# The patch embedding multiplies in full single precision, without splitting into halves

## The edit

The embedding keeps weights and images in plain single precision. One product takes the place of three, so a group has 32 matmuls of 90 rows in place of 96 matmuls of 96 rows, and they read the loaded image itself. The image comes in three buffers of a whole group each, loaded in two transfers, and a buffer is loaded again when the products of its group are done. VectorE alone copies the transposed weights. The buffers of halves, the padding of rows 90 to 95 with zeros and their semaphores are gone, and the loops over groups are unrolled.

```diff
@@ -130,41 +130,31 @@
             sb = lambda name, shape, dt=F32: ctx.enter_context(nc.sbuf_tensor(name, shape, dt))
             sem = lambda name: self.semaphore(ctx, name)
             w_nat = sb("tok_w", [96, 2, CH * PATCH])
-            wT_high, wT_low = sb("tok_wT_high", [96, PATCH, C], F32R), sb("tok_wT_low", [96, PATCH, C], F32R)
+            wT = sb("tok_wT", [96, PATCH, C])
             bias = sb("tok_bias", [128, 2])
-            xs = [sb(f"x_half{a}", [96, HB, N * PATCH]) for a in range(2)]
-            high = [sb(f"x_high{i}", [96, GB, N * PATCH], F32R) for i in range(2)]
-            low = [sb(f"x_low{i}", [96, GB, N * PATCH], F32R) for i in range(2)]
+            SLOTS = 3
+            xs = [sb(f"x_group{i}", [96, GB, N * PATCH]) for i in range(SLOTS)]
             psT = [ctx.enter_context(nc.psum_tensor(f"tok_psT{i}", [128, 512], F32)) for i in range(2)]
             psY = [[ctx.enter_context(nc.psum_tensor(f"tok_y{i}{k}", [128, 512], F32)) for k in range(2)]
                    for i in range(2)]
             w_in, b_in = sem("tok_w_in"), sem("tok_b_in")
-            x_in = [sem(f"x_in{a}") for a in range(2)]
-            turned, wT_high_made, wT_made = sem("tok_turned"), sem("tok_wT_high_made"), sem("tok_wT_made")
-            wT_padded = sem("tok_wT_padded")
-            padded, const_made = sem("tok_padded"), sem("const_made")
-            high_made = [sem(f"x_high_made{i}") for i in range(2)]
-            low_made = [sem(f"x_low_made{i}") for i in range(2)]
-            split_done = [sem(f"x_split{a}") for a in range(2)]
-            y_done = [sem(f"y_done{i}") for i in range(2)]
-            y_kept_act = [sem(f"y_kept_act{i}") for i in range(2)]
-            y_kept_dve = [sem(f"y_kept_dve{i}") for i in range(2)]
+            x_in = [sem(f"x_in{i}") for i in range(SLOTS)]
+            turned, wT_made, const_made = sem("tok_turned"), sem("tok_wT_made"), sem("const_made")
+            y_done = [sem(f"y_done{k}") for k in range(2)]
+            y_kept_act, y_kept_dve = sem("y_kept_act"), sem("y_kept_dve")
             block = ctx.enter_context(nc.Block())
-            half = lambda a: slice(HB * a, HB * a + HB)

             @block.sync
             def _(sp):
                 sp.dma_start(w_nat[:, :, :], inp["L0_tok_W"].rearrange("(h e) f -> e h f", h=2)).then_inc(w_in, 16)
                 sp.dma_start(bias[0:CA, 0:1], inp["L0_tok_b"][0:CA].rearrange("(e a) -> e a", a=1)).then_inc(b_in, 16)
                 sp.dma_start(bias[0:CB, 1:2], inp["L0_tok_b"][CA:C].rearrange("(e a) -> e a", a=1)).then_inc(b_in, 16)
-                for a in range(2):
-                    sp.wait_ge(padded, a + 1)
-                    sp.dma_start(xs[a][0:CH, :, :], x_d[HB * a:HB * a + HB].rearrange("b c t -> c b t")).then_inc(x_in[a], 16)
-                with sp.Fori(0, G - 1) as g:
+                for g in range(G):
+                    if g >= SLOTS:
+                        sp.wait_ge(y_done[1], g - SLOTS + 1)
                     for a in range(2):
-                        sp.wait_ge(split_done[a], g + 1)
-                        sp.dma_start(xs[a][0:CH, :, :], x_d[bass.ds((g + 1) * GB + HB * a, HB)].rearrange("b c t -> c b t"))\
-                          .then_inc(x_in[a], 16)
+                        sp.dma_start(xs[g % SLOTS][0:CH, HB * a:HB * a + HB, :],
+                                     x_d[g * GB + HB * a:g * GB + HB * a + HB].rearrange("b c t -> c b t")).then_inc(x_in[g % SLOTS], 16)

             @block.gpsimd
             def _(pool):
@@ -183,96 +173,41 @@
                         mm = pe.transpose(psT[k % 2][0:CH, 96 * j:96 * j + 96], src, self.ident[0:96, 0:96])
                     mm.then_inc(turned, 1)
                 pe.wait_ge(wT_made, PATCH // 2)
-                for s in range(2):
-                    pe.sem_inc(y_done[s], 1)
-                with pe.Fori(0, G // 2) as i:
-                    for s in range(2):
-                        pe.wait_ge(low_made[s], i * 2 + 2)
-                        pe.wait_ge(y_kept_act[s], i + 1)
-                        pe.wait_ge(y_kept_dve[s], i + 1)
-                        parts = ((wT_high, low[s]), (wT_low, high[s]), (wT_high, high[s]))
-                        for n, (w, x) in enumerate(parts):
-                            for k in range(2):
-                                cols, rows = seg(k)
-                                for p in range(PATCH):
-                                    mm = pe.matmul(psY[s][k][0:rows, 0:GT], w[:, p, cols], x[:, :, p:N * PATCH:PATCH],
-                                                   start=(n == 0 and p == 0), stop=(n == 2 and p == PATCH - 1))
-                        mm.then_inc(y_done[s], 1)
-
-            def over_groups(eng, split, keep):
-
-                split(0, 0)
-                with eng.Fori(0, G // 2 - 1) as i:
-                    split(i, 1)
-                    keep(i, 0)
-                    split(i + 1, 0)
-                    keep(i, 1)
-                split(G // 2 - 1, 1)
-                keep(G // 2 - 1, 0)
-                keep(G // 2 - 1, 1)
-
-            two_weights = lambda w, k: w[0:CH, 2 * k:2 * k + 2, :].rearrange("c p e -> c (p e)")
+                for g in range(G):
+                    pe.wait_ge(x_in[g % SLOTS], 32 * (g // SLOTS) + 32)
+                    if g >= 2:
+                        pe.wait_ge(y_kept_act, g - 1)
+                        pe.wait_ge(y_kept_dve, g - 1)
+                    for k in range(2):
+                        cols, rows = seg(k)
+                        for p in range(PATCH):
+                            mm = pe.matmul(psY[g % 2][k][0:rows, 0:GT], wT[0:CH, p, cols],
+                                           xs[g % SLOTS][0:CH, :, p:N * PATCH:PATCH], start=(p == 0), stop=(p == PATCH - 1))
+                        mm.then_inc(y_done[k], 1)

             @block.vector
             def _(dve):
-                for a in range(2):
-                    dve.memset(xs[a][64:96, :, :], 0.0).then_inc(padded, 1)

                 dve.wait_ge(const_made, 5)
                 dve.tensor_reduce(self.half_mask[:, :], self.head_mask[:, :].rearrange("p (r s) -> p s r", s=2), AX.X, ALU.add)
+                for k in range(PATCH // 2):
+                    dve.wait_ge(turned, k + 1)
+                    dve.tensor_copy(wT[0:CH, 2 * k:2 * k + 2, :].rearrange("c p e -> c (p e)"), psT[k % 2][0:CH, 0:384])\
+                       .then_inc(wT_made, 1)
+                dve.wait_ge(b_in, 32)
                 dve.wait_ge(const_made, CONSTANTS)
-
-                for w in (wT_high, wT_low):
-                    dve.tensor_copy(w[64:96, :, :], self.zeros[64:96, :].rearrange("c (a e) -> c a e", a=1).to_broadcast([32, PATCH, C]))\
-                       .then_inc(wT_padded, 1)
-                dve.wait_ge(wT_padded, 2)
-                for k in range(PATCH // 2):
-                    dve.wait_ge(wT_high_made, k + 1)
-                    dve.tensor_tensor(two_weights(wT_low, k), psT[k % 2][0:CH, 0:384], two_weights(wT_high, k).bitcast(F32),
-                                      ALU.subtract).then_inc(wT_made, 1)
-                dve.wait_ge(b_in, 32)
-                for s in range(2):
-                    dve.sem_inc(y_kept_dve[s], 1)
-
-                def split(i, s):
-
-                    for a in range(2):
-                        dve.wait_ge(high_made[s], i * 2 + a + 1)
-                        dve.tensor_tensor(low[s][:, half(a), :], xs[a][:, :, :], high[s][:, half(a), :].bitcast(F32),
-                                          ALU.subtract).then_inc(low_made[s], 1)
-                        dve.wait_ge(low_made[s], i * 2 + a + 1)
-                        dve.sem_inc(split_done[a], 1)
-
-                def keep(i, s):
-                    dve.wait_ge(y_done[s], i + 2)
-                    dve.tensor_scalar(hT[1][0:CB, bass.ds((i * 2 + s) * GT, GT)], psY[s][1][0:CB, 0:GT],
-                                      bias[0:CB, 1:2], None, ALU.add).then_inc(y_kept_dve[s], 1)
-
-                over_groups(dve, split, keep)
+                for g in range(G):
+                    dve.wait_ge(y_done[1], g + 1)
+                    dve.tensor_scalar(hT[1][0:CB, GT * g:GT * g + GT], psY[g % 2][1][0:CB, 0:GT], bias[0:CB, 1:2], None, ALU.add)\
+                       .then_inc(y_kept_dve, 1)

             @block.scalar
             def _(act):
-                act.wait_ge(wT_padded, 2)
-                for k in range(PATCH // 2):
-                    act.wait_ge(turned, k + 1)
-                    act.activation(two_weights(wT_high, k), psT[k % 2][0:CH, 0:384], ACT.Copy).then_inc(wT_high_made, 1)
                 act.wait_ge(b_in, 32)
-                for s in range(2):
-                    act.sem_inc(y_kept_act[s], 1)
-
-                def split(i, s):
-
-                    act.wait_ge(y_done[s], i + 1)
-                    for a in range(2):
-                        act.wait_ge(x_in[a], (i * 2 + s) * 16 + 16)
```

(14 more changed lines are left out.)

## The computation

```python
def _L0_tok_ref(x, W, b):                  # x (64, 90, 750), W (192, 1440), b (192,)
    B, C, T = x.shape
    n = T // PATCH                         # PATCH = 16, n = 46
    patches = x[:, :, :n * PATCH].reshape(B, C, n, PATCH)
    patches = patches.transpose(0, 2, 1, 3).reshape(B, n, C * PATCH)
    return jnp.einsum('bnf,ef->bne', patches, W) + b

h = _L0_tok_ref(x, L0_tok_W, L0_tok_b)
h = h + _L0_attn_ref(_layernorm(h, axis=-1), ...)
...
```

## Baseline

| | |
|---|---|
| median of three runs | 2175.72 us (2159.63 to 2175.98) |
| span of the profiled execution | 2157.5 us |
| TensorE matmul busy, whole span | 1867.8 us (87%) |
| VectorE busy, whole span | 990.2 us (46%) |
| ScalarE busy, whole span | 619.7 us (29%) |
| stretch from the first embedding product to the last, 28.8 to 268.6 us | TensorE busy 239.8 of 239.8 us, granted clock 1.00, transfers 60 GB/s |

### One profiled run, no edit

One profiled execution on the slowest core, in us unless ns is written; L12 is line 12 of the kernel. 1 busy time (PEld: TensorE's weight loads), 2 busy tenths in 40 slices (PEclk: granted clock), 3 DMA queues, 4 the chain that ended last, 5 costly groups with the idle time before them and its releaser, 6 DMA issues. The chain is left out here.

```text
span 2157.5 us, 28681 instructions
## 1 busy us (share of the span) xinstructions
PE 1867.8 (87%) x9483; PEld 1281.6 (59%) x9484; DVE 990.2 (46%) x2020; ACT 619.7 (29%) x920; POOL 179.1 (8%) x239
## 2 busy tenths in 40 slices
PE   5999978999998469957899999999997809999991
PEld 4888745666655447735555555555555806777771
DVE  4222064555544212224486778677766332222223
ACT  2222032232222012202165556555652201111110
POOL 1000000000000210040000000000000043000045
PEclk9999976878866579966899999999997558999996
DMA  5322000000001411110000000000000772111123
GB/s 139 79 61 57 0 11 1 0 0 0 0 0 38 125 40 31 33 50 9 0 1 1 0 0 0 0 0 0 0 0 0 182 233 69 32 33 33 33 71 88
DMA packets 70370, 78.15 MB, mean 36 GB/s; under 512 B 6836, under 2 KB 59767, under 8 KB 70330
## 3 DMA queue, kind: packets, MB, share of 16 engines
q1 hardware_dynamic: 63420, 64.10, 11.2%
q0 software_dynamic: 6912, 13.58, 2.1%
HBM read 47.87 MB, written 29.79 MB: 36 GB/s over the span
## 5 line engine op out<-in xcount | busy, mean ns | idle before, releaser
L927 PE MATMUL a_ps_ring<-a_kmix,a_q_masked 102*92 102x368 f32 x768 | 253.7, 475 | 14.5 <-ACT a_kmix L1014 8.1
L1676 PE MATMUL ffn_ps_hid<-ffn_w,ffn_xt 96*128 (+1 forms) x632 | 224.6, 498 | 0.6 <-issue 0.6
L1087 DVE SCALAR_TENSOR_TENSOR a_mid<-a_maps,a_conv_wide,a_mid 92x368 f32<-92x368 f32 x336 | 200.9, 598 | 11.9
L1726 ACT ACTIVATE ffn_hid<-ffn_ps_hid 128x768 f32<-128x768 f32 x79 | 64.1, 811 | 453.9 <-PE ffn_ps_hid L1676 453.9
L927 PEld LDWEIGHTS a_ps_ring<-a_kmix,a_q_masked 102*92 102x92 f32 x768 | 116.8, 159 | 118.4 <-issue 33.0
L1044 ACT ACTIVATE a_maps<-a_ps_ring 92x736 f32<-92x736 f32 x192 | 149.7, 780 | 118.0 <-PE a_ps_ring L927 118.0
L1693 PE MATMUL ffn_ps_y<-ffn_w,ffn_hidT 128*128 x948 | 167.2, 326 | 2.5 <-DVE ffn_hidT L1738 2.5
L902 PE MATMUL a_ps_ring<-xT,a_kmixT 96*96 (+3 forms) x512 | 164.9, 473 | 0.0
L1676 PEld LDWEIGHTS ffn_ps_hid<-ffn_w,ffn_xt 96*128 96x128 f32 (+1 forms) x632 | 116.8, 195 | 68.4 <-issue 7.2
L1693 PEld LDWEIGHTS ffn_ps_y<-ffn_w,ffn_hidT 128*128 128x128 f32 x948 | 152.2, 190 | 3.5 <-issue 3.0
L1734 DVE COPY ffn_xt<-ffn_ps_x_turned 96x256 f32<-96x256 f32 x79 | 33.2, 420 | 212.9 <-PE ffn_ps_x_turned L1664 212.9
(11 more groups left out here) (237 smaller groups left out, 2715.8 us busy)
## 6 DMA issues: line engine op xcount, KB each, us to landing
x_half<-in_x SPq DMA_DIRECT2D x16, 1035.0 KB, 7.9
ffn_x_tile<-ffn_sorted_x SPq DMA_DIRECT2D x79, 96.0 KB, 1.9
ffn_sorted_y<-ffn_y SPq DMA_DIRECT2D x79, 96.0 KB, 1.6
ffn_sorted_x<-zeros SPq DMA_DIRECT2D x1, 5088.0 KB, 18.6
ffn_sorted_y<-zeros SPq DMA_DIRECT2D x1, 5088.0 KB, 21.0
ffn_w<-in_L_ffn_W SPq DMA_DIRECT2D x2, 2304.0 KB
ffn_w<-in_L_ffn_W SPq DMA_DIRECT2D x8, 576.0 KB
ffn_sorted_x<-zeros SPq DMA_DIRECT2D x1, 2496.0 KB, 10.3
```

The source lines that it names most:

```text
L927: mm = pe.matmul(ring[job % 2][0:NN, j, 0:O1 * N], qm[:, p // 3, p % 3, b, :], kmix[:, p // 3, b, :, :], start=True, stop=True)
L1087: ins = dve.scalar_tensor_tensor(out=mid[p % 2][:, :, :], in0=m[:, :, o, :], scalar=const(p, W2 + o), in1=mid[p % 2][:, :, :], op0=ALU.mul ...
L1676: mm = pe.matmul(psH[s][:, half, 0:F // 2], xt[s][0:r, k, :], w1[k][0:r, :, :].rearrange("c e f -> c (e f)")[:, bass.ds(e * F + half * (F ...
L1726: act.activation(hid[s][:, :].rearrange("p (a f) -> p a f", a=2), psH[s][:, :, 0:F // 2], func).then_inc(h_kept[s], 1)
```

## Timing with the edit

New time over old: 1.0294, so slower.

The change made the kernel slower: 2230.64 us, median of four runs (2225.14 to 2245.72), against 2167.91 us for the kernel before (four runs with one more beside these, 2159.63 to 2175.98). The ratio is 1.0294 with a 95% interval of 1.0234 to 1.0354. The prediction had 2082 us. Ratios in this document leave out runs over 1.5% above the fastest of their kernel, which concerns two of the four with consecutive columns and 96 rows.

What follows compares the result with a forecast made beforehand. TensorE was taken to bound the embedding: 80 us from the products plus 9 us from the start gave 89 us, from 2175.7 to about 2087; given an earlier run at 2159.6, it took 2082 us, range 2062 to 2100.

Steps and rivals of the forecast that it cites:

- The price of a record, 312 ns: Embedding products: each plain 368-column matmul is two records of 0.312 us, as in the mixed keys at full clock.
- The other side: Embedding products: strided plain records might take twice 312 ns, products 320 us, kernel about 2247 us; slower by over 1%: 0.04.
- The start, 9 us: Before the embedding's first product: without splits it can begin at about 20 us instead of 28.8, 9 us earlier.
- No wait for loads: Embedding's later image groups: they need 106 GB/s, below the 161 GB/s seen, and three buffers run ahead, so no wait.
- The tail: End of the embedding: one addition of bias, expected to stay.
- the forecast's 160 us: Embedding products: 256 plain matmuls as 512 records take 160 us against 240, a gain of 80 us.

## Review

### Why the prediction was wrong

The main cause of the slower kernel is the price of a plain single-precision matmul whose 368 columns are read at every 16th element. The trace shows it as two records of 617 ns, 1234 ns in all, against 3 x 312 = 936 ns for the three fp32r matmuls that it replaced. Over 256 matmuls that is 316 us against 240 us. The number that shows it: with the same 256 matmuls, rows padded to 96 and consecutive columns, the records took 160.4 us and the kernel 2077.78 us (it multiplies other samples, so it shows a price and is no replacement); with the rows padded and the stride kept they took 316.6 us.

- **The price of a record, 312 ns: this step failed.** The prediction took it from the second attention, where plain matmuls read consecutive elements at the upper clock (2.4 GHz). The embedding has neither. A plain record at stride 16 took 617 ns at both levels of the clock, with 96 rows; a consecutive one took 614 ns at the lower level and 309 ns at the upper. So with the stride a record goes at the pace that consecutive columns have at the lower clock, and the upper clock gives nothing back.
- **The equality that misled.** The old fp32r matmul and the plain record both showed 312 ns, so three against two looked like 240 against 160 us. They were alike by chance: the fp32r matmul was one record at the lower clock and with the stride (on consecutive columns it took 168 ns at the upper clock), and the plain record was one on consecutive columns at the upper clock. In like conditions a plain matmul, two records, costs about four times an fp32r one: 2 x 617 to 312 with the stride, 2 x 613 to 307 on consecutive columns at the lower clock, 2 x 309 to 168 at the upper. Three fp32r products are the cheaper side in each.
- **The other side, given 4 in 100.** The prediction said that no row showed a plain product at this stride, and that twice the price would give 320 us for the products and 2247 us. That is what happened (316.5 us, 2230.64 us). The rival was sized well and its chance was far too low: the whole forecast hung on that price, and no row supported it.
- **The start, 9 us: right in kind.** Without splits the first product began at 17.25 us in place of 28.82, 11.6 us earlier.
- **No wait for loads: right.** TensorE was busy for 316.48 of 316.60 us. The products took twice the time forecast, so this alone is a mild test; but with 96 rows and consecutive columns the loads kept up with products of 160.4 us as well.
- **The tail: right.** One addition of bias, as before.

So the change won 11.6 us at the start and lost 76.7 us in the products, +65 us, and the fastest runs of the two kernels differ by 65.5 us.

The clock alone does not explain the loss. Both embeddings ran at the lower level: the first change of clock that their traces record is a rise behind the embedding. But with the stride the upper level would have bought the changed kernel nothing: strided plain records kept at 0.62 us while the clock was up. The clock does explain why consecutive columns with 90 rows gave nothing either (614 ns a record, 2220.85 us): it never went up in that embedding. To reach the forecast's 160 us both had to change, the step between columns and the clock. The Trainium skill, "TensorE: Matmul & The Clock Gate", Part 1, says that the throttled clock is the default and that activity releases it. The trace agrees with the first half, since in each run whose clock rose in the embedding the first matmuls went at the lower clock's pace (613 ns before 309); the second half was not enough here, as 314 us without a gap did not release it.

### What to carry to other kernels

A matmul's price is read from a row with the same type, the same step between columns and the same clock; where no such row exists, the price is open, and one short run of the product in its place settles it. Before trading three fp32r products for one plain product, count four parts against three, and compare both sides at one clock and one step. With columns side by side and the clock up a plain product took 160 us here where three strided fp32r products at the lower clock took 240; three fp32r products under the plain product's conditions would come to 256 x 3 x 168 ns = 129 us, an estimate from the 168 ns that was measured. Laying the columns side by side costs work that no run here measured.

### What the runs showed of the hardware that was not expected

- A step of two elements (8 bytes) is enough to halve the pace at the upper clock: fp32r 327 ns against 168. The Trainium skill, "SBUF — State Buffer", in its note on cachelines, has lines of 16 bytes of which two hits suffice for full rate, up to four single-precision elements apart. The measurement differs: at a step of two, where a line still holds two of the columns, the full price was due. At the lower clock a step of 16 cost next to nothing: fp32r 312 ns against 307, a plain record 618 against 614.
- Strided products didn't keep the clock. It fell some 5 us after they took over from consecutive ones (3.4 to 6.5 us in eight places), although TensorE stayed busy, and it did not rise in 316 us of them.
- Plain matmuls on consecutive elements raised the clock with 96 rows (4 us after the first product) and not with 90 rows (in 314 us), but with 90 rows they kept it up for 19.5 us once it was up. What decides this was not found: beside the six rows of zeros, the two kernels differ in the zeroing at their start.
- The granted clock of 1.00 ahead of the first recorded change of a trace can't be trusted. In the run with 96 rows and consecutive columns it reads 1.00 from 20 to 30 us, while the distance between records halved at 22.8 us. The duration of the weight loads tells more: 283 ns and then 163 there, and 255 (lower clock) or 180 (upper) where columns are read with a step.
